# Attention probabilities of two q tiles in eight: split in f16 parts by GpSimd and turned by DMA, in a cross-attention and FFN layer

## What was changed

In each head the q tiles are worked in the order 0, 2, 4, 6, 1, 3, 5, 7. The tiles of steps 0 and 4 (q tiles 0 and 1) aren't turned by TensorE. ScalarE takes their exponential with a bias raised by 14 log 2, into slots of `probs` of their own; GpSimd makes a high and a low f16 part of each (two instructions of 128x1024 elements), and SyncE issues a DMA transpose of each part, four of 128x1024 f16 a head, into `probs_cut_T`. GpSimd also splits the values of the head. TensorE takes the 256 q columns of these two tiles in three f16 passes in column group 0, interleaved with the f32 matmuls of the other three groups. The halves to be turned by TensorE are twelve a head and not sixteen; ScalarE copies seven of them and VectorE five (nine and seven before). The values' matmuls lie at steps 5 and 7 of the next head and 1 and 3 of the one behind it. Beside this, q is loaded with one DMA in place of two, the output's scratch has its two parts side by side (one store in place of two, one load in place of two), and the first two heads' operands are loaded ahead of the last chunk's v and q stores.

The diff, cut to its core:

```diff
@@ -41,6 +42,7 @@
 OUT_SCALE = 16.0
 SCORE_SCALE = 4.0
 MASKED = -(2.0**100)
+PROBS_LOG_SCALE = 14 * math.log(2)
 
 
 class Shapes:
...
@@ -223,7 +225,7 @@
 
                         if later(c):
                             act.wait_ge(v_stored, c * TT * DMA)
-                        act.activation(v_out[:, j], bank, ACT.Copy, scale=1 / WEIGHT_SCALE).then_inc(product_hi, 1)
+                        act.activation(v_out[:, j], bank, ACT.Copy, scale=OUT_SCALE / WEIGHT_SCALE).then_inc(product_hi, 1)
                     else:
 
                         if which == 2:
...
@@ -526,6 +528,15 @@
             sp.dma_start(rel_raw[0:P - 1, s.REL // P - 1, :], io["rel_emb"][full:, :]).then_inc(rel_loaded, DMA)
             sp.dma_start(b1_raw[:], io["b1"].rearrange("e (f p) -> (e f) p", p=P)).then_inc(b1_loaded, DMA)
 
+            def load_first_heads():
+                sp.wait_ge(rel_stored, s.B * DMA)
+                for stored in (q_stored, k_stored, v_stored):
+                    sp.wait_ge(stored, (NCH - 1) * TT * DMA)
+                for p in range(2):
+                    load_scores_operands(sp, s, scratch, keep, p, p)
+                    load_skew(sp, s, scratch, keep, p, p)
+                    load_values(sp, s, scratch, keep, p, p)
+
             def chunk(c, more):
                 if more:
                     sp.wait_ge(turned, ctx_item(c) + KT)
...
@@ -557,14 +570,6 @@
                 sp.dma_start(scratch["rel"][b * s.H:(b + 1) * s.H, :], rel_T[:]).then_inc(rel_stored, DMA)
             with sp.Fori(1, NCH - 1) as c:
                 chunk(c, True)
-
-            sp.wait_ge(rel_stored, s.B * DMA)
-            for stored in (q_stored, k_stored, v_stored):
-                sp.wait_ge(stored, (NCH - 1) * TT * DMA)
-            for p in range(2):
-                load_scores_operands(sp, s, scratch, keep, p, p)
-                load_skew(sp, s, scratch, keep, p, p)
-                load_values(sp, s, scratch, keep, p, p)
             chunk(NCH - 1, False)
             for stored in (k_stored, v_stored):
                 sp.wait_ge(stored, NCH * TT * DMA)
...
@@ -574,13 +579,11 @@
 
 def load_scores_operands(sp, s, scratch, keep, n, p):
     HEAD = s.DK * s.S
-    for r in range(2):
-
-        rows = slice(2 * s.DK * r, 2 * s.DK * (r + 1))
-        sp.dma_start(keep["q_parts"][rows, p], bass.AP(scratch["q"], n * 2 * HEAD, [[s.S, 2 * s.DK], [1, s.S]])
-                     ).then_inc(keep["q_loaded"][p], DMA)
-        sp.dma_start(keep["k_parts"][rows, p], bass.AP(scratch["k"], n * 2 * HEAD + r * s.S,
-                                                       [[2 * s.S, s.DK], [0, 2], [1, s.S]])
+    sp.dma_start(keep["q_parts"][:, p], bass.AP(scratch["q"], n * 2 * HEAD, [[s.S, 2 * s.DK], [0, 2], [1, s.S]])
+                 ).then_inc(keep["q_loaded"][p], DMA)
+    for part in (HI, LO):
+        sp.dma_start(keep["k_parts"][part::2, p], bass.AP(scratch["k"], n * 2 * HEAD + part * s.S,
+                                                          [[2 * s.S, s.DK], [0, 2], [1, s.S]])
                      ).then_inc(keep["k_loaded"][p], DMA)
 
 
...
@@ -605,9 +608,8 @@
     pool.wait_ge(o_high, m + 1)
     pool.tensor_tensor(o_cut[:, p, LO], o_head[:, p], o_cut[:, p, HI], ALU.subtract).then_inc(o_low, 1)
     pool.wait_ge(o_low, m + 2)
-    for part in (HI, LO):
-        pool.dma_start(bass.AP(scratch["o"], part * s.T * s.D + m * s.DK * s.S, [[QC, 4], [s.S, s.DK], [1, QC]]),
-                       o_cut[:, p, part]).then_inc(keep["o_stored"][p], DMA)
+    pool.dma_start(bass.AP(scratch["o"], m * s.DK * 2 * s.S, [[2 * QC, 4], [2 * s.S, s.DK], [1, 2 * QC]]),
+                   o_cut[:, p]).then_inc(keep["o_stored"][p], DMA)
 
 
 
...
@@ -653,18 +654,26 @@
     QC = S // CHUNKS
 
 
+    ORDER = [0, 2, 4, 6, 1, 3, 5, 7]
+    BY_DMA = {0: 0, 4: 1}
+    LATER_TILES = QT - len(BY_DMA)
+
+    def slot_of(step):
+        return 4 if step == 4 else step % 4
+
     items, first_item = [], []
     for t in range(QT):
         first_item.append(len(items))
+        if (t - LAG) % QT in BY_DMA:
+            items.append(("hole", t, 0))
+            continue
         items += [("half", t, 0), ("half", t, 1)]
-        if t == 3:
-            items.append(("hole", t, 0))
         if t == 5:
             items.append(("spread", t, 0))
     PER = len(items)
     T_BANKS = 3
     assert PER % T_BANKS == 0
-    ACT_HALVES = {(t, 0) for t in range(QT)} | {(3, 1)}
+    ACT_HALVES = {(t, 0) for t in range(QT)} | {(6, 1)}
 
     spread_idx = items.index(("spread", 5, 0))
 
...
@@ -715,8 +724,8 @@
             k -= T_BANKS
 
 
-    VALUES_NEXT = {4: (0, 1), 6: (2, 3)}
-    VALUES_AFTER = {0: (4, 5), 2: (6, 7)}
+    VALUES_NEXT = {5: (0,), 7: (1, 2, 3)}
+    VALUES_AFTER = {1: (4,), 3: (5, 6, 7)}
 
     with ExitStack() as ctx:
         sb = lambda name, shape, dt: ctx.enter_context(nc.sbuf_tensor(name, shape, dt))
...
@@ -724,12 +733,16 @@
         q_parts, k_parts, v_head, skew = keep["q_parts"], keep["k_parts"], keep["v_head"], keep["skew"]
         biased = sb("biased", [P, 4, S], F32)
         neg_max = sb("neg_max", [P, 2 * QT], F32)
-        probs = sb("probs", [P, 4, S], F32)
+        neg_max_scaled = sb("neg_max_scaled", [P, 2, len(BY_DMA)], F32)
+        probs = sb("probs", [P, 5, S], F32)
+        probs_cut = keep["qk_cut"]
+        probs_cut_T = sb("probs_cut_T", [P, 2, 2, QT, len(BY_DMA) * P], F16)
+        v_cut = sb("v_cut", [P, 2, 2, QT, DK], F16)
         row_sum = sb("row_sum", [P, 2, QT], F32)
         recip = sb("recip", [P, 2, QT], F32)
         recip_rows = sb("recip_rows", [P, 2, CHUNKS, DK], F32)
         spread = sb("spread", [P, 2, QC], F32)
-        probs_T = sb("probs_T", [P, 2, QT, S], F32)
+        probs_T = sb("probs_T", [P, 2, QT, LATER_TILES * P], F32)
         o_head = keep["o_head"]
         mask_u = sb("mask_u", [P, 2, S], U8)
         penalty = sb("penalty", [P, 2, S], BF16)
...
@@ -781,9 +802,8 @@
 
         @block.sync
         def _(sp):
-            def scores_side(i, p):
-
-                n = i * 2 + p
+            def scores_side(n, p):
+
                 sp.wait_ge(scores_ready, QT * n - QT)
                 load_scores_operands(sp, s, scratch, keep, n, p)
                 sp.wait_ge(bias_done, QT * n - QT)
...
@@ -794,22 +814,43 @@
                 sp.wait_ge(values_ready, n - 1)
                 load_values(sp, s, scratch, keep, n, p)
 
+            def turn_probs(n, p, u):
+
+                for part, ready in ((HI, probs_high), (LO, probs_low)):
+                    sp.wait_ge(ready, n * 2 + u + 1)
+                    if not isinstance(n, int):
+                        settle(sp, sp_gate)
+                    if part == HI and real(n, 2):
+                        sp.wait_ge(values_ready, n - 1)
+                        if not isinstance(n, int):
+                            settle(sp, sp_gate)
+                    sp.dma_start_transpose(out=probs_cut_T[:, p, part, :, u * P:(u + 1) * P],
+                                           in_=probs_cut[:, 2 * u + part].rearrange("p a b -> p (a b)")
+                                           ).then_inc(probs_turned[u], DMA)
+
+            def head(i, p):
+                n = i * 2 + p
+                if real(n, 1) and not (isinstance(n, int) and n == NH - 1):
+                    scores_side(n + 1, 1 - p)
+                turn_probs(n, p, 0)
+                if real(n, 2):
+                    values_side(n, p)
+                turn_probs(n, p, 1)
+
             sp.wait_ge(keep["q_stored"], s.NCH * s.TT * DMA)
 
             load_residual(sp, s, io, keep, 0, keep["x_first_loaded"])
             for k in range(s.STAGES):
                 load_weight_pair(sp, s, io, keep, 0, k)
-            scores_side(1, 0)
-            scores_side(1, 1)
-            values_side(2, 0)
-            with sp.Fori(2, NH // 2) as i:
-                scores_side(i, 0)
-                values_side(i * 2 - 1, 1)
-                scores_side(i, 1)
-                values_side(i * 2, 0)
-            values_side(NH - 1, 1)
             for p in range(2):
-                sp.wait_ge(o_stored[p], s.H * DMA)
+                head(0, p)
+            with sp.Fori(1, NH // 2 - 1) as i:
+                for p in range(2):
+                    head(i, p)
+            for p in range(2):
+                head(NH // 2 - 1, p)
+            for p in range(2):
+                sp.wait_ge(o_stored[p], s.H // 2 * DMA)
             load_attention(sp, s, scratch, keep, 0, keep["o_first_loaded"])
 
         @block.gpsimd
...
@@ -827,12 +869,34 @@
                 pool.tensor_copy(recip_rows[:], recip[:, 1 - p].rearrange("p (c u) -> p u c", u=2).unsqueeze(3)
                                  .to_broadcast([P, 2, CHUNKS, DK])).then_inc(recip_repeated, 1)
 
+            def cut_probs(n, u):
+
+                step = 4 * u
+                pool.wait_ge(probs_ready, QT * n + step + 1)
+                if real(n, 1):
+                    pool.wait_ge(probs_turned[u], n * 2 * DMA)
```

(113 more changed lines are left out.)

## What the kernel has to compute

```python
query = (layernorm(x) @ w_q.T)      # 4 x 16 heads x 1024 x 32; key_ and value from ctx
scores = einsum('bhqd,bhkd->bhqk', query, key_) / sqrt(32)
scores = scores + rel_bias           # rel_emb[q - k + 1023], per head
attn = softmax(where(mask, scores, -1e9))
x = x + einsum('bhqk,bhkd->bhqd', attn, value) @ w_o.T
# eight experts, 512 tokens each, 512 -> 2048 -> 512
x = x + (gelu(layernorm(x) @ w1 + b1) @ w2 + b2)
```

## The kernel as it stood

| what | value |
|---|---|
| time, median of 3 runs | 2097.12 us |
| the profiled execution, its own time | 2098.35 us |
| its span | 2096.4 us |
| busy over the span | PE 97%, PEld 55%, DVE 70%, ACT 60%, POOL 12% |
| attention stage (turning of probabilities in the trace) | about 342 to 1354 us of the span |
| busy in 690 to 1020 us of it (330 us) | PE 323.10, DVE 290.50, ACT 302.34, POOL 59.70 us |
| DMA engines' share in the same stretch | 0.36, 109 GB/s |
| granted TensorE clock in that stretch | 1.00 |

### Its profile

How to read it: one execution, slowest core, us unless ns; L and a number is a source line. 1 busy time by engine, 2 the same in 40 slices (tenths; PEclk the granted TensorE clock), 3 DMA queues, 4 the chain that set the end, 5 groups by cost and what they waited for, 6 DMA issues and landing times. The chain is left out here.

```text
span 2096.4 us, 44065 instructions
## 1 busy us (share of the span) xinstructions
PE 2033.1 (97%) x14194; PEld 1146.0 (55%) x14194; DVE 1472.2 (70%) x2467; ACT 1260.9 (60%) x2135; POOL 242.8 (12%) x413
## 2 busy tenths in 40 slices
PE   7999979999999999999999999799999999999999
PEld 5444436666666666666666666444444444444444
DVE  5755528888888888888888888576465555645452
ACT  4333329999999999999999999433233232323221
POOL 1100001121111112112111111200000000000000
PEclk9999989999999999999999999999999999999999
DMA  6877674433333333343333333355343534535210
GB/s 215 216 219 196 185 201 149 127 105 103 118 116 104 109 123 107 102 127 107 104 112 121 105 105 98 117 186 186 121 144 105 150 120 141 177 112 164 81 41 21
DMA packets 261324, 274.47 MB, mean 131 GB/s; under 512 B 147664, under 2 KB 197968, under 8 KB 261200
## 3 DMA queue, kind: packets, MB, share of 16 engines
q1 hardware_dynamic: 241232, 228.32, 35.9%
q0 software_dynamic: 20032, 45.30, 6.9%
HBM read 216.20 MB, written 42.47 MB: 123 GB/s over the span
## 5 line engine op out<-in xcount | busy, mean ns | idle before, releaser
L887 DVE CUSTOM_DVE_ANT_0 biased<-ps_attend,skew 128x1024 f32<-128x1024 f32 x512 | 619.0, 1218 | 123.2 <-PE ps_attend L980 110.0
L924 ACT ACTIVATE probs<-biased,neg_max 128x1024 f32<-128x1024 f32 x512 | 590.5, 1153 | 70.6 <-DVE neg_max L887 53.2
L997 PE MATMUL ps_attend<-ident,probs 128*128 128x128 f32 x4096 | 553.3, 275 | 22.6 <-ACT probs_T L937 12.8
L997 PEld LDWEIGHTS ps_attend<-ident,probs 128*128 128x128 f32 x4096 | 472.6, 141 | 161.8 <-ACT probs_T L937 46.4
L1207 ACT ACTIVATE hidden<-ps_feed,b1T 128x512 f32<-128x512 f32 x128 | 88.0, 687 | 495.4 <-PE ps_feed L1376 495.3
L1376 PE MATMUL ps_feed<-xT,w_cut 128*128 128x512 f16 x1536 | 351.9, 381 | 1.8 <-DVE xT L1267 1.4
L1386 PE MATMUL ps_feed<-w_cut,h_cut 128*128 128x512 f16 x1536 | 349.8, 379 | 0.0
L937 ACT COPY probs_T<-ps_attend 128x512 f32<-128x512 f32 x576 | 324.6, 574 | 15.3 <-PE ps_attend L997 15.3
L980 PE MATMUL ps_attend<-k_parts,q_parts 128*128 128x512 f16 x1024 | 308.7, 383 | 4.4 <-issue 3.7
L903 DVE COPY probs_T<-ps_attend 128x512 f32<-128x512 f32 x448 | 304.0, 679 | 1.4 <-PE ps_attend L997 1.2
L960 PE MATMUL ps_attend<-probs_T,v_head 128*32 128x256 f32 x4096 | 273.7, 385 | 0.6 <-DVE o_head L876 0.6
(11 more groups left out here) (86 smaller groups left out, 1465.4 us busy)
## 6 DMA issues: line engine op xcount, KB each, us to landing
weights_in<-in_w SPq DMA_DIRECT2D x128, 512.0 KB, 4.8
skew<-rel_scratch SPq DMA_DIRECT2D x64, 960.0 KB, 4.8
q_parts<-q_scratch SPq DMA_DIRECT2D x128, 128.0 KB, 2.7
k_parts<-k_scratch SPq DMA_DIRECT2D x128, 128.0 KB, 2.8
c_in<-in_ctx SPq DMA_DIRECT2D x8, 1024.0 KB, 5.8
x_in<-in_x POOLq DMA_DIRECT2D x8, 1024.0 KB, 7.1
k_scratch<-qk_cut SPq DMA_DIRECT2D x32, 256.0 KB, 2.5
v_scratch<-v_out SPq DMA_DIRECT2D x32, 256.0 KB, 2.5
```

The source lines that it names most:

```text
L887: dve.tensor_tensor_reduce(out=biased[:, t % 4], in0=ps[:, 2 * (t % 2):2 * (t % 2) + 2].rearrange("p b k -> p (b k)"), in1=skew[:, p, at:a ...
L924: act.activation(probs[:, unit % 4], biased[:, unit % 4], ACT.Exp, bias=neg_max[:, col:col + 1], scale=-1.0, accum_out=row_sum[:, par, uni ...
L997: ins = pe.transpose(bank[:, k * P:(k + 1) * P], probs[:, (t - LAG) % 4, kt * P:(kt + 1) * P], ident[:])
```

## Timing with the edit

The edit saved 4.1% of the run time.

The kernel after took 2011.16 us, the median of four runs from 2009.57 to 2012.58, against 2096.77 us for the kernel before on the same chip: a ratio of 0.9588, 95% interval 0.9577 to 0.9599. That is 85.6 us less. The profiled execution took 2009.57 us, with a span of 2008.0 us against 2096.4.

The account below looks back on a forecast made before the run. TensorE was taken to set the attention stage's pace, with ScalarE and VectorE close behind. 2097 us less 83 us (64 heads times 1.3 us) less 2 us for earlier loads gave 2012 us, range 1975 to 2060 us.

Parts of the forecast that it names:

- The transposes at 2.1 us a head: TensorE, attention stage: 16 of a head's 64 block transposes go; eight hold it about 1.04 us, so 2.1 us less.
- the floor of 14.0 us: TensorE, attention stage: from 15.9 us a head, 2.1 us less and 0.2 us more leave a floor near 14.0 us.
- ScalarE and VectorE close behind: Attention stage: busy about 13.4 and 12.7 us a head, close to TensorE; mutual waits grow, new period 14.6 us.
- The 0.2 us for the f16 passes: Values' matmuls on TensorE: an f16 group beside three f32 groups, more and shorter matmuls, estimated 0.2 us more a head.
- 64 times 1.3 us: Attention stage, 64 heads: the period falls from 15.9 to 14.6 us, 1.3 us a head, 83 us in all.
- The added work off the path: GpSimd some 12 us of 14.6 a head, SyncE about 12.5 us: off the path if it keeps up.
- The strongest way to the other side: SyncE's in-order issue sets the pace: 4 us a large transpose, about 18.5 us a head, kernel about 2265 us.
- The earlier loads, 2 us: First heads' operands: loading them earlier may give 2 us more.

## Review

### Why the prediction was right

It forecast 2012 us and 2011.16 were measured. The mechanism was right: TensorE paces the attention stage, loses a part of its transposes, and the two engines close behind it keep the gain below TensorE's own relief. That the number is so close is partly luck, since several terms were off and made up for each other.

**The main cause.** TensorE set the pace of the attention stage, and the change takes 16 of its 64 f32 block transposes a head away. With 16 such transposes put back on TensorE and nothing else, the kernel took 2118 us, 107 us more: all of the gain and more. In steady heads that is 1.75 us a head; the time from head to head fell by 1.34 us (15.91 to 14.57). The other 0.41 us a head is what the rest of the change, its fewer copies included, costs while TensorE turns as much as before.

**The transposes at 2.1 us a head, and the floor of 14.0 us.** The price was too high. It took twice the length of a merged row of eight, 1.04 us, but the next matmuls begin before that row's end, 0.87 us after its start, in the kernel before:

```profile
702.10 1.04 PE L997 MATMUL ps_attend<-ident,probs 128*128 128x128 f32 x8
...
702.97 0.59 PE L980 MATMUL ps_attend<-k_parts,q_parts 128*128 128x512 f16 x2
```

Twice 0.87 is 1.74 us, what the experiment gave. The starting point was too high as well: 15.9 us is the time from head to head, with 0.33 us in it for which TensorE stood idle, and its busy time was 15.58 us (323.10 of 330 us). From there the same terms, 2.1 us off and 0.2 us on, give 13.7 us. Measured is a busy time of 14.12 us (319.97 of 330 us, 14.57 us a head). So the floor of 14.0 us came out by two errors of about 0.35 us that cancelled. The 0.2 us for the f16 passes can't be read in the values' own stretches, about 4.0 us a head before and after; but with the transposes put back TensorE was busy 0.16 us a head more than before, so the rest of the change does load it by about that. Which part of it does is not shown.

**ScalarE and VectorE close behind, so that the period is not the floor.** The forecast put the time from head to head at 14.6 us, 0.6 above the floor; it was 14.57 us, 0.45 above TensorE's busy time. Busy times a head were 13.01 us on ScalarE (13.4 forecast) and 13.08 us on VectorE (12.7 forecast: the sum left out its two new additions to the row maximum, 0.14 us each). Why ScalarE came out lower is not shown. How much these two engines matter was left unpriced. With four PSUM copies a head put back and the transposes left off, the kernel took 2072.5 us, 61 us more, although both engines were busy at most 14.3 us in a head of 15.6 us; four small matmuls on TensorE are in that. With instructions of like length that touch no PSUM bank, and no such matmuls, it was still 49 us more, and TensorE stood 0.94 us a head waiting for banks to be read out. The two parts of the relief don't add up, 107 and 61 us against 86 for both: beside the kernel before (2098 us), the rest of the change with only the copies fewer was no gain (2118 us), and with only the transposes fewer some 25 us (2072.5 us, about 5 of them from the earlier loads). The gain needed both. A kernel with both put back and the rest of the change in place was not run.

**64 times 1.3 us.** The time from head to head fell by 1.34 us, 86 us in 64 heads; the stage became shorter by 82.3 us. Most of the difference lies in the first four heads, which took 58.7 us after and 60.1 us before.

**The added work off the path.** It holds to about 10 us: without splits and DMA transposes the kernel took 2000.9 us. The sizes were too high. GpSimd's cast and subtraction of 1024 elements took 1.04 and 2.15 us, not four times the 0.40 and 0.67 us of 256 elements, so GpSimd was busy about 9.5 us a head (216.35 of 330 us), not 12. SyncE's large transposes were put at 2.6 us each to issue and took 1.29 us in the median. The strongest way to the other side, a head paced by SyncE at 4 us a transpose, was therefore never near. What was left out is what the transposes do to the DMA engines: their busy share went from 0.36 to 0.84.

**The earlier loads, 2 us.** The term was too small: with these loads put back where they were the kernel took 2016.9 us, about 4 to 6 us more, with the first scores 6.3 us later.

### What to carry to other kernels

When the busiest engine stands at 98% and the next two at 92% and 88% of a stretch, price a relief of all three together: taken from the first alone it gave some 25 us here, from the others alone nothing, from all 86. Price a matmul or transpose by the distance from its start to the start of the next, and not by the length of its row, which runs into the next one; and start a sum of busy times from busy time, and not from the time from head to head. A wait that is new in the profile is not yet a cost: ScalarE's, 0.66 us twice a head, could be more than halved by moving an instruction, but the waits went elsewhere and the time did not move. Work moved to idle engines and DMA is cheap but not free, and its price showed where the DMA engines were busiest, at the start of the stage.

### What the runs showed of the hardware

- The DMA engines were busier for each byte of these transposes than for the plain traffic. Between the kernel without the transposes and the kernel after, traffic rose by 74 GB/s (120 to 194) and the busy share by 0.45 (0.39 to 0.84), which is 164 GB/s for a full share; the plain traffic of the kernel before moved 109 GB/s at 0.36, 303 GB/s for a full share. The Trainium skill, "Advanced Engine Details and Errata", section "X-Bar Transpose (TRN2)", says that transpose DMAs are as fast as regular ones; these runs show nearly twice the busy time a byte, and the measurement decides. The transposes' packets were small, 67 MB in 270,000 packets, about 250 bytes each; how much of the price is the transposing and how much the packets, no run here separates.
- GpSimd's large casts and subtractions did not slow VectorE's pass that reads PSUM and one SBUF tensor: 1218 ns in the mean before, 1219 ns after. In the kernel where VectorE added a block in SBUF to itself, that instruction took 864 ns in the mean for 512 columns (685 at the shortest), against 676 for a PSUM copy of that size, and GpSimd's subtraction for the values rose from 675 to 945 ns:

```profile
L893 POOL TENSOR_TENSOR v_cut<-v_head,v_cut 128x256 f16<-128x256 f32 x23 | 21.7, 945 | 1.8
```

  The Trainium skill, "SBUF — State Buffer", section "SBUF: two separate sides", says that VectorE instructions with two SBUF inputs contend with GpSimd's for a shared port, held for a whole instruction, and that other ports don't contend; the trace agrees in that both engines' instructions grew longer and the PSUM pass did not. That the port is held for a whole instruction these means don't show.
- Issuing a DMA transpose took SyncE 1.29 us for 128x1024 elements in the median and 1.27 us for 128x512: its issue time did not grow with the size.
